# Decoder layer with routed experts on one core: first expert loads before the program's turn, cross layer norm in place, low weight halves all on VectorE

## The chip, the cores and the metric

One core of a Trainium2 chip runs the whole layer. The metric is the device time of one execution in microseconds, the median of the runs shown. A profile comes from one further execution and has its own time.

## What is computed

One post-norm decoder layer on x of 8 batches x 256 tokens x 256 features: causal self-attention with 16 heads, cross-attention to a context with a key mask, and a feed-forward of 8 experts of width 1024, of which each token uses two.

```python
x = _layernorm(x + _L0_attn_ref(x, w_qkv, w_out, bandha_gate))
x = _layernorm(x + _L0_xattn_ref(x, ctx, ctx, mask, Wq, bq, Wk, bk, Wv, bv, Wo, bo))
...
g = softmax(h @ Wr)
top2_w, top2_idx = top_k(g, 2)
hid = relu(einsum('bsh,ehf->bsef', h, W1))
expert_out = einsum('bsef,efh->bseh', hid, W2)
...
x = _layernorm(x + sum(top2_out * top2_w))
```

## The kernel before, in words

Two programs run one after the other, `attention` (L266) and `experts` (L1329), each a block of five engine programs; a barrier stands between them, so the second starts on all engines when the first has ended on all. Every wait is written by hand on named semaphores; there is no scheduler. `Router` (L110) holds what both use, `Stream` (L146) the buffers of one attention.

**Attention.** A loop of `B + 2` = 10 iterations (L377) pipelines three batches: iteration i does self-attention of batch i, the maxima of cross-attention of batch i-1 and the rest of cross-attention of batch i-2. An iteration has two halves of `H + LAG` = 21 steps. In each step PE computes scores of a head of one attention to find row maxima (L639, L643) and, five steps behind, the scores of the other attention's head, transposed, for the exponentials (L670, L674). Operands are split into three bf16 parts; SP stacks the parts by DMA (`stack`, L404: six copies of 128 KB), and PE needs the stack of a half before its first head. Where PE would idle ahead of it, it runs filler matmuls (`fill`, L617). The maxima's parts come by `stack_max` (L412).

In every half ScalarE's queue loads one 1 MB weight matrix of an expert into `stage` (`load_matrix`, L959, at step `MOVE` = 7), and VectorE finds its largest magnitude at step 16 (`measure`, L1222). From these come power-of-two scales (L1293 to L1300), so that weights can be used as a high and a low f16 half.

Cross layer norm writes `C.out` (L1151); SP copies it into `x2` (L476), GpSimd scatters its rows to the chosen experts' places in DRAM, `xs_d` (L581), PE transposes it for the router. VectorE's `route` (L1170) has the steps of the router: step 3 gives places and running counts, step 4 the slots and gate weights. After the loop VectorE makes the tables of tiles (L1307 to L1327): `rest` (first row behind each expert's last), `owner` (the expert of a tile) and `source` (its first row). SP writes zeros behind each expert's rows (L482 to L486), since a tile always takes 256 rows. Then the attention program ends on SP.

**Experts.** 23 tiles of 256 rows. PE per tile: four transposes of x (L1514), 48 matmuls for the hidden layer (`hidden`, L1526), 48 for the output of the tile before (`output`, L1538). Matmuls come as three products of high and low halves. Weights of a tile:

```python
act.activation(w1[:, j % 2, 0]..., raw1[:, j % 2], ACT.Identity, scale=scale[:, 0, j:j + 1])
dve.scalar_tensor_tensor(w1[:, j % 2, 1]..., raw1[:, j % 2], scale[:, 0, j:j + 1], w1[:, j % 2, 0]..., ALU.mult, ALU.subtract)
```

that is, ScalarE casts the high half (`high_w1` L1557, `high_w2` L1564), VectorE makes the low half of w_1 (`low_w1`, L1673). The low half of w_2 is made by GpSimd in two passes for tiles 0 to 17 (`POOL_TILES`, L1480 to L1486) and by VectorE for 18 to 22 (`low_w2`, L1680). VectorE also casts x (`evac_x`, L1651), makes the low half of the hidden layer (L1664) and copies y out (L1671). ScalarE applies ReLU and stores y to DRAM.

SP's queue order per tile is what couples them (L1453): w_1 of tile j+2 (waits for the low w_1 of j), w_2 of j+1 (waits for the low w_2 of j-1), then x of j+2. At the head of the experts' program VectorE makes the table of scales per tile, slots and factors (L1617 to L1649). When the used tiles' y are stored, GpSimd gathers each token's two rows (L1500), and VectorE and ScalarE add, normalise and hand the groups to SP for storing.

## Time and profile before

| | us |
|---|---|
| median of 3 runs | 893.89 |
| lowest, highest | 892.32, 895.65 |
| the profiled execution | 898.02 |
| its span | 896.3 |

| engine | busy us | share of the span |
|---|---|---|
| PE | 703.9 | 79% |
| VectorE (DVE) | 576.3 | 64% |
| ScalarE (ACT) | 367.1 | 41% |
| GpSimd (POOL) | 354.4 | 40% |

How to read it: a busy share is an average over stages that have different limits, so the windows view cuts the span into stretches. PEclk is the clock granted to PE, 1.00 for 2.4 GHz and 0.50 for 1.2 GHz; DMA is the mean busy share of 16 DMA engines. In the timeline a row has start, length, engine, line, operation and `out<-in`, and in brackets how long the engine was idle and what ended it; SPq and ACTq are the instructions that issue DMAs, PEld are weight loads. The buffer `raw<-w` is a load of expert weights, `xin<-sorted_x` one of a tile's rows. In the waits view a line has the total of us waited, the times, and the longest.

### The profile page before, as it was taken

The numbers are of one execution on the slowest core, as the hardware profiler recorded it, in microseconds if no ns is written. First come the engines' busy times: TensorE is split into PE (matmuls) and PEld (weight loads), VectorE is DVE, ScalarE is ACT, GpSimd is POOL, SyncE is SP. The second block draws the span as 40 slices with busy tenths as digits, with TensorE's granted clock in tenths as the row PEclk, the third lists the DMA queues.
The fourth block names the chain that finished last, engine by engine and source line by source line (L and its number), as shares of the span: only waits on it lengthen the run. The fifth ranks groups of instructions, "written<-read, shape, count | busy, mean of one in ns | idle before, by whom it ended". The sixth has DMA issues, their size and how long they took to land. (4 is left out here: it accounts for less than half of the span.)

```text
span 896.3 us, 16473 instructions
## 1 busy us (share of the span) xinstructions
PE 703.9 (79%) x6328; PEld 551.3 (62%) x6328; DVE 576.3 (64%) x1200; ACT 367.1 (41%) x617; POOL 354.4 (40%) x216
## 2 busy tenths in 40 slices
PE   3576788988888889889897775039999999999920
PEld 3445665766657657666565443029898888889810
DVE  7446566866877668667765262457786766678555
ACT  2032144434453444434534323036655655556213
POOL 6102220241122402411203011238999999960472
PEclk8769899999999999999999878559999999999965
DMA  8375758755776587546644400395756756768243
GB/s 181 66 149 107 114 86 113 128 114 68 138 135 110 108 115 131 116 67 134 121 89 134 57 16 22 130 310 171 279 189 239 272 198 235 243 239 283 72 144 114
DMA packets 101733, 128.57 MB, mean 143 GB/s; under 512 B 7672, under 2 KB 90520, under 8 KB 101656
## 3 DMA queue, kind: packets, MB, share of 16 engines
q1 hardware_dynamic: 80968, 95.54, 46.8%
q10 hardware_dynamic: 17616, 23.60, 9.0%
q0 software_dynamic: 3072, 8.39, 3.0%
q8 instruction: 50, 0.82, 0.4%
q14 instruction: 27, 0.22, 0.1%
HBM read 83.31 MB, written 16.53 MB: 111 GB/s over the span
## 5 line engine op out<-in xcount | busy, mean ns | idle before, releaser
L912 ACT ACTIVATE p<-ps 128x384 f32<-128x384 f32 (+1 forms) x256 | 132.3, 542 | 99.2 <-PE ps L675 49.9
L1526 PE MATMUL ph<-xTt,w 128*128 128x256 f16 x1104 | 126.3, 275 | 0.0
L1538 PE MATMUL py<-w,hid 128*128 128x256 f16 x1104 | 124.1, 273 | 0.0
L1067 DVE TENSOR_REDUCE cross_mx<-pm 128x2 f32<-128x512 f32 x128 | 84.2, 686 | 60.6 <-PE pm L639 60.6
L1526 PEld LDWEIGHTS ph<-xTt,w 128*128 128x128 f16 x1104 | 109.2, 99 | 13.2
L1538 PEld LDWEIGHTS py<-w,hid 128*128 128x128 f16 x1104 | 108.0, 98 | 12.5
L1484 POOL TENSOR_SCALAR raw<-raw,tile_scale 128x2048 f32<-128x2048 f32 x18 | 104.2, 5791 | 19.0 <-ACT w L1568 19.0
L1486 POOL TENSOR_TENSOR w<-raw,w 128x2048 f16<-128x2048 f32 x18 | 93.3, 5186 | 1.5
L1580 ACT ACTIVATE hid<-ph 128x512 f16<-128x512 f32 x92 | 54.6, 597 | 90.0 <-PE ph L1526 90.0
L1070 DVE TENSOR_REDUCE self_mx<-pm 128x3 f32<-128x384 f32 x128 | 68.2, 554 | 31.4 <-PE pm L644 30.2
L581 POOL DMA_INDIRECT sorted_x<-cross_out,slot x32 | 31.6, 987 | 142.3 <-DVE slot L1214 135.0
L1664 DVE SCALAR_TENSOR_TENSOR hid<-ph,hid 128x512 f16<-128x512 f32 x92 | 61.6, 688 | 38.6 <-ACT hid L1580 38.6
L1676 DVE SCALAR_TENSOR_TENSOR w<-raw,tile_scale,w 128x2048 f16<-128x2048 f32 x23 | 65.0, 2828 | 25.8 <-ACT w L1561 25.7
L643 PE MATMUL pm<-self_ks,self_qs 96*128 96x128 bf16 (+1 forms) x256 | 50.0, 252 | 30.3 <-DMA self_ks<-self_kp 18.4
L537 POOL CAST self_qp<-self_qf 128x512 bf16<-128x512 f32 x7 | 4.3, 612 | 158.9 <-DVE self_qf L1048 158.9
L639 PE MATMUL pm<-cross_ks,cross_qs 99*128 99x256 bf16 x256 | 50.6, 286 | 14.9 <-DMA cross_qs<-cross_qp 8.4
L670 PE MATMUL ps<-cross_qs,cross_ks 102*128 102x256 bf16 x256 | 47.7, 282 | 12.3 <-ACT p L912 11.8
L1561 ACT ACTIVATE w<-raw,tile_scale 128x2048 f16<-128x2048 f32 x23 | 45.9, 1995 | 26.6 <-DMA raw<-w 26.6
L674 PE MATMUL ps<-self_qs,self_ks 99*128 99x256 bf16 (+1 forms) x256 | 52.0, 262 | 5.2 <-DMA self_qs<-self_npT 3.4
L1568 ACT ACTIVATE w<-raw,tile_scale 128x2048 f16<-128x2048 f32 x23 | 46.0, 2000 | 23.3 <-DMA raw<-w 23.3
L1500 POOL DMA_INDIRECT yg<-sorted_y,slot x32 | 32.9, 1027 | 48.1 <-DMA sorted_y<-yt 38.7
L643 PEld LDWEIGHTS pm<-self_ks,self_qs 96*128 96x128 bf16 x256 | 24.4, 99 | 43.8 <-issue 21.4
(262 smaller groups left out, 1262.9 us busy)
## 6 DMA issues: line engine op xcount, KB each, us to landing
raw<-w SPq DMA_DIRECT2D x46, 1024.0 KB, 6.6
stage<-w ACTq DMA_DIRECT2D x16, 1024.0 KB, 6.1
self_qs<-self_qp SPq DMA_DIRECT2D x48, 128.0 KB, 7.4
cross_ks<-cross_kp SPq DMA_DIRECT2D x48, 128.0 KB, 5.4
cross_qs<-cross_qp SPq DMA_DIRECT2D x48, 128.0 KB, 4.8
xin<-sorted_x SPq DMA_DIRECT2D x23, 256.0 KB, 5.5
sorted_y<-yt ACTq DMA_DIRECT2D x23, 256.0 KB, 6.4
self_ks<-self_kp SPq DMA_DIRECT2D x42, 128.0 KB, 8.7
```

Of the source, the lines that this page charges most:

```text
L643: pe.matmul(bank[:, o:o + n], q[:, t * P:(t + 1) * P], k[:, 0:n], start=True, stop=False)
L674: pe.matmul(bank[:, o:o + n], k[:, t * P:(t + 1) * P], q[:, t * P:S], start=True, stop=False)
L912: act.activation(p[:, h % (2 * FOUR), 0:n], ps[:, h % 2, 0:n], ACT.Exp).then_inc(exp_done, 1)
L1067: last = dve.tensor_reduce(T.mx[:, :, h], bank.rearrange("p (t k) -> p t k", t=TT), X, ALU.max)
L1070: last = dve.tensor_reduce(T.mx[:, :, h], bank[:, 0:3 * P].rearrange("p (t k) -> p t k", t=3), X, ALU.max)
L1484: pool.tensor_scalar(raw2[:, u], raw2[:, u], scale[:, 1, j:j + 1], None, ALU.mult).then_inc(w2_scaled, 1)
L1486: pool.tensor_tensor(w2[:, j % 3, 1].rearrange("p k n -> p (k n)"), raw2[:, u], w2[:, j % 3, 0].rearrange("p k n -> p (k n)"), ALU.subtrac ...
L1526: last = pe.matmul(o, w1[:, u, a, k, f * P:(f + 1) * P], xT[:, u, b, k], start=(n == k == 0), stop=(n == len(PRODUCTS) - 1 and k == KT - 1))
L1538: last = pe.matmul(py[:, u, t * D:(t + 1) * D], hid[:, u, a, f, t * P:(t + 1) * P], w2[:, j % 3, b, f], start=(f == n == 0), stop=(f == FT ...
L1580: act.activation(hid[:, u, 0, 2 * f:2 * f + 2], ph[:, f].rearrange("p (f t) -> p f t", f=2), ACT.Relu)\
L1664: dve.scalar_tensor_tensor(hid[:, u, 1, 2 * f:2 * f + 2], ph[:, f].rearrange("p (f t) -> p f t", f=2), 0.0, hid[:, u, 0, 2 * f:2 * f + 2], ...
L1676: dve.scalar_tensor_tensor(w1[:, j % 2, 1].rearrange("p k n -> p (k n)"), raw1[:, j % 2], scale[:, 0, j:j + 1], w1[:, j % 2, 0].rearrange( ...
```

## The change

- `raw1`, `xin` and their semaphores move to `Router`, so that both programs hold them. In attention, `stage` and `raw` are views of `raw1`, and the source tiles of both streams are `xin`'s halves.
- SP's program of attention ends with loads of w_1 of tiles 0 and 1 and of x of tiles 0 and 1; the experts' SP program starts with w_2 of tile 0.
- `rest` is made after the seventh batch (step 4 of `route`, batch 6), and the zeros, now 512 rows for each expert, are issued in iteration 8. GpSimd's scatters of the last batch wait for them.
- Step 4 of `route` is cut in two: gate weights are step 5, which for the last batch comes after the tables. The scales are computed at the head of iteration 9, the tables of scales per tile in attention's program.
- Cross layer norm writes `x2`; its copy by SP and the waits of its writer go.
- `MOVE` is 0 (7 for the very first load). PE ends its attention program with 150 filler matmuls (`FILL_END`).
- In the experts' program GpSimd has no weight work. `low_w1` of tile 0 and its high half go by halves of k. The other tables (slots, used tiles, gates, factors) stand in VectorE's steps 2 to 5.

```diff
-POOL_TILES = 18
...
+FILL_END = 150
...
-MOVE = 7
+MOVE = 0
...
         self.wo = sb("wo", [P, KT, D], F32)
-        self.src = sb("src", [P, TT, D], F32)
+        self.src = R.xin[:, cross]
...
-        self.out = sb("out", [P, TT, D], F32)
+        self.out = None if cross else sb("out", [P, TT, D], F32)
...
-    stage = sb("stage", [P, KT * F], F32)
-    raw = sb("raw", [P, 4, KT, D], F32)
+    stage = R.raw1[:, 0]
+    raw = R.raw1[:, 1].rearrange("p (m k n) -> p m k n", m=4, k=KT)
...
-            if has(i, -2):
-                b = i - 2
-                wait(sp, C.ln_done, b + 1)
-                sp.dma_start(x2[:, bass.ds(b * TT, TT)], C.out[:]).then_inc(x2_written, 16)
             if has(i, -1):
                 stack_max(C, i - 1, 1 - odd)
+            if i == B:
+
+                sp.wait_ge(rest_ready, 1)
+                for e in range(E):
+                    row = sp.value_load(R.rest[0:1, e:e + 1], min_val=0, max_val=E * ROOM - TILE - S)
+                    sp.dma_start(R.xs_d[bass.ds(row, TILE + S)].rearrange("(n p) d -> p n d", p=P),
+                                 R.zeros[:].unsqueeze(1).to_broadcast((P, (TILE + S) // P, D))).then_inc(room_cleared, 16)
 
         schedule(iteration)
 
-        sp.wait_ge(rest_ready, 1)
-        for e in range(E):
...
-        sp.wait_ge(x2_written, 16 * B)
-        sp.wait_ge(mask_written, 16 * (3 + E))
+        sp.wait_ge(owner_ready, 1)
+        sp.wait_ge(largest_ready, 2 * E)
+        sp.wait_ge(placed, 5)
+
+        def load_first(j):
+            expert = sp.value_load(R.owner[0:1, j:j + 1], min_val=0, max_val=E - 1)
+            sp.dma_start(R.raw1[:, j].rearrange("p (k n) -> p k n", k=KT),
+                         w_1[bass.ds(expert, 1)].rearrange("o (k p) n -> p (o k) n", p=P))\
+              .then_inc(R.w1_in[j], 16)
+
+        load_first(0)
+        sp.wait_ge(source_ready, 1)
+        sp.wait_ge(scattered, 16 * TOP * TT * B)
+        for j in range(2):
+            row = sp.value_load(R.source[0:1, j:j + 1], min_val=0, max_val=E * ROOM)
+            sp.dma_start(R.xin[:, j], R.xs_d[bass.ds(row, TILE)].rearrange("(t p) d -> p t d", p=P))\
+              .then_inc(R.x_in[j], 16)
+            if j == 0:
+                load_first(1)
+        sp.wait_ge(mask_written, 16 * 3)
...
+                if i - 2 == B - 1:
+                    pool.wait_ge(room_cleared, 16 * E)
...
-                                                C.out[:, t], None).then_inc(scattered, 16)
+                                                x2[:, (i - 2) * TT + t], None).then_inc(scattered, 16)
...
         schedule(iteration)
+        pe.wait_ge(max_read, C.through(B - 1))
+        fill(pm[:, 0, 0:P], FILL_END)
...
-                if has(i, 0) and s == MOVE:
+                if has(i, 0) and s == (MOVE if i > 0 else 7):
...
-        load_x(0, 0)
-        load_w1(0)
-        load_w1(1)
         load_w2(0)
-        load_x(1, 1)
...
-        for j in range(POOL_TILES):
-            low_w2(j)
...
+            if j == 0:
+                high_w2(0)
             if j + 2 < NTILE:
                 high_w1(j + 2)
...
-        act.wait_ge(scale_ready, 1)
-        high_w1(0)
+        for k in range(KT):
+            wait(act, w1_in[0], 16)
+            act.activation(w1[:, 0, 0, k], raw1[:, 0, k * F:(k + 1) * F], ACT.Identity, scale=scale[:, 0, 0:1])\
+               .then_inc(w1_high, 1)
         high_w1(1)
-        high_w2(0)
...
-        low_w1(0)
-        low_w1(1)
+        for k in range(KT):
+            dve.wait_ge(w1_high, k + 1)
+            last = dve.scalar_tensor_tensor(w1[:, 0, 1, k], raw1[:, 0, k * F:(k + 1) * F], scale[:, 0, 0:1],
+                                            w1[:, 0, 0, k], ALU.mult, ALU.subtract)
+        last.then_inc(w1_low, 1)
         evac_x(0, 0)
...
                 evac_x(j + 1, 1 - u)
+            if j == 0:
+                low_w1(1)
             low_hidden(j, u)
+            if j == 0:
+                low_w2(0)
             if j + 2 < NTILE:
                 low_w1(j + 2)
-            if POOL_TILES <= j + 1 < NTILE:
+            if j in (2, 3, 4, 5):
+                (slots, used_tiles, gates, factors)[j - 2]()
+            if j + 1 < NTILE:
                 low_w2(j + 1)
```

How the change moves the instructions, at two places. First SP's queue at the end of attention and the head of the experts' program, before (the last of eight stores of zeros, four rows each, then the program's turn):

```order
L484 TENSOR_LOAD rest
L484 ISA x2
L485 ISA
L485 DMA sorted_x<-zeros 128x2x256
L259 UNCONDITIONAL_BRANCH [waits mask_written,x2_written]
L1423 UNCONDITIONAL_BRANCH [waits barrier_Pool_Activation_PE_DVE_SP_release]
L1443 TENSOR_LOAD source
L1443 ISA x2
L1444 ISA
L1444 DMA xin<-sorted_x 128x2x256
```

and now, from the first load of a weight:

```order
L503 DMA raw<-w 128x2x1024
L511 TENSOR_LOAD source [waits scattered,source_ready]
L511 ISA x2
L512 ISA
L512 DMA xin<-sorted_x 128x2x256
L502 TENSOR_LOAD owner
L502 ISA x2
L503 ISA
L503 DMA raw<-w 128x2x1024
L511 TENSOR_LOAD source
L511 ISA x2
```

Behind these come the issue of x of tile 1, the end of the attention program and the wait for the barrier, and then w_2 of tile 0:

```order
L512 ISA
L512 DMA xin<-sorted_x 128x2x256
L269 UNCONDITIONAL_BRANCH [waits mask_written]
L1462 UNCONDITIONAL_BRANCH [waits barrier_Pool_Activation_PE_DVE_SP_release]
L1474 TENSOR_LOAD owner
```

The zeros now stand inside iteration 8, directly ahead of the first load in SP's queue, and the four first loads stand ahead of the barrier, three of them behind the wait for the scatters.

Second, VectorE's first instructions of the experts' program behind its tables, before:

```order
L1676 SCALAR_TENSOR_TENSOR w<-raw,tile_scale,w 128x2048 [waits w1_high,dve_chain2]
L1676 SCALAR_TENSOR_TENSOR w<-raw,tile_scale,w 128x2048 [waits w1_high]
L1655 TENSOR_SCALAR xTt<-pt 128x512 [waits t_done]
L1657 SCALAR_TENSOR_TENSOR xTt<-pt,xTt 128x512 [waits x_high]
L1655 TENSOR_SCALAR xTt<-pt 128x512 [waits t_done]
```

and now, at the very start of its program:

```order
L1711 SCALAR_TENSOR_TENSOR w<-raw,tile_scale,w 128x1024 [waits w1_high] x2
L1677 TENSOR_SCALAR xTt<-pt 128x512 [waits t_done]
L1679 SCALAR_TENSOR_TENSOR xTt<-pt,xTt 128x512 [waits x_high]
L1677 TENSOR_SCALAR xTt<-pt 128x512 [waits t_done]
L1679 SCALAR_TENSOR_TENSOR xTt<-pt,xTt 128x512 [waits x_high]
L1698 SCALAR_TENSOR_TENSOR w<-raw,tile_scale,w 128x2048 [waits w1_high]
L1686 SCALAR_TENSOR_TENSOR hid<-ph,hid 128x512 [waits relu_done] x4
L1705 SCALAR_TENSOR_TENSOR w<-raw,tile_scale,w 128x2048 [waits w2_high]
L1698 SCALAR_TENSOR_TENSOR w<-raw,tile_scale,w 128x2048 [waits w1_high]
L1705 SCALAR_TENSOR_TENSOR w<-raw,tile_scale,w 128x2048 [waits w2_high]
```

The low half of the second w_1 (L1698) comes behind the casts of x of both tiles, and the step of tile 0 holds two low halves of w_2 (L1705).

## Rows read from the trace of the kernel before

**Rows 1.** Page part 4, the chain that ended last, shares of the span by line.
```profile
POOL raw L1484 10%; POOL w L1486 9%; POOL yg L1500 3%; PE ph L1526 3%; PE py L1538 2%; DMA raw<-w 1%; DMA xin<-sorted_x 1%; ACT w L1561 0%; ACT y L1599 0%; DVE y L1722 0%; PE pt L1514 0%; DMA yg<-sorted_y,slot 0%; DVE w L1676 0%; DMA sorted_y<-yt 0%; ACT w L1568 0%
```

**Rows 2.** Windows: length, busy us (count) PE PEld DVE ACT POOL, PEclk, DMA, GB/s.
```profile
536.00:566.00 30.00, 16.94 (x126) 9.52 (x126) 7.21 (x28) 10.32 (x21) 3.98 (x4) 0.82 0.07 27
566.00:581.20 15.20, 0.02 (x1) 0.00 (x0) 5.94 (x33) 0.00 (x0) 3.89 (x5) 0.50 0.49 173
606.00:829.60 223.60, 220.19 (x2002) 196.14 (x2001) 162.22 (x166) 128.86 (x123) 188.49 (x35) 1.00 0.69 235
790.00:835.00 45.00, 44.45 (x408) 39.78 (x406) 38.37 (x37) 25.23 (x25) 9.77 (x2) 1.00 0.68 235
```

**Rows 3.** Groups by line, 640 to 788 us, then the last one from 790 to 835.
```profile
L1484 POOL TENSOR_SCALAR raw<-raw,tile_scale 128x2048 f32<-128x2048 f32 x13 | 76.8, 5906 | 0.0
L1486 POOL TENSOR_TENSOR w<-raw,w 128x2048 f16<-128x2048 f32 x14 | 74.1, 5295 | 1.2
L1676 DVE SCALAR_TENSOR_TENSOR w<-raw,tile_scale,w 128x2048 f16<-128x2048 f32 x14 | 43.9, 3135 | 15.7 <-ACT w L1561 15.7
...
L1676 DVE SCALAR_TENSOR_TENSOR w<-raw,tile_scale,w 128x2048 f16<-128x2048 f32 x4 | 9.4, 2350 | 3.4 <-ACT w L1561 3.4
```

**Rows 4.** Timeline of PE and of SP's queue in the expert stage.
```profile
606.01 0.60 PE L1514 MATMUL pt<-ident,xin 128*128 128x128 f32 x4
...
616.93 0.60 PE L1514 MATMUL pt<-ident,xin 128*128 128x128 f32 x4
...
628.63 0.66 PE L1514 MATMUL pt<-ident,xin 128*128 128x128 f32 x4 [0.62 <-DMA xin<-sorted_x]
...
829.60 0.60 PE L1514 MATMUL pt<-ident,xin 128*128 128x128 f32 x4
...
622.89 0.38 SPq L1444 DMA_DIRECT2D xin<-sorted_x  x1
```

**Rows 5.** Timeline of all engines at the turn from attention to experts.
```profile
565.82 0.19 PE L738 MATMUL cross_pp<-chosen,all_ones 128*128 128x8 bf16 x2
...
570.04 8.86 SPq L485 DMA_DIRECT2D sorted_x<-zeros  x8
...
570.27 0.34 DVE L1317 TENSOR_REDUCE owner_f<-passed 128x23 f32<-128x184 f32 x1
...
571.38 0.96 POOL L581 DMA_INDIRECT sorted_x<-cross_out,slot  x1 [0.30 <-issue]
...
581.15 0.20 POOL L1474 MEMSET ident<- 128x128 f32 x1 [8.81 <-POOLq L259]
...
581.88 0.42 SPq L1444 DMA_DIRECT2D xin<-sorted_x  x1
...
583.09 1.53 SPq L1428 DMA_DIRECT2D raw<-w  x2
...
584.86 1.09 PE L1514 MATMUL pt<-ident,xin 128*128 128x128 f32 x4 [18.84 <-DMA xin<-sorted_x]
...
589.44 2.00 ACT L1561 ACTIVATE w<-raw,tile_scale 128x2048 f16<-128x2048 f32 x1 [26.06 <-DMA raw<-w]
...
591.55 4.80 DVE L1676 SCALAR_TENSOR_TENSOR w<-raw,tile_scale,w 128x2048 f16<-128x2048 f32 x2 [4.17 <-ACT w L1561]
...
598.71 7.46 PE L1526 MATMUL ph<-xTt,w 128*128 128x256 f16 x48
```

**Rows 6.** Half turn of an attention iteration, and PE's wait list, 76 to 530 us.
```profile
263.43 3.79 SPq L410 DMA_DIRECT2D cross_qs<-cross_qp  x6
...
268.33 1.09 ACT L912 ACTIVATE p<-ps 128x512 f32<-128x512 f32 x2 [0.31 <-PE ps L670]
...
PE pm L639 <- DMA cross_qs<-cross_qp: 8.4, 5, 3.0
```

**Rows 7.** Two runs of filler matmuls on PE, at either clock.
```profile
503.85 2.40 PE L620 MATMUL pm<-tri_qk,identb 128*128 128x128 bf16 x40
...
531.48 2.74 PE L620 MATMUL cross_pp<-tri_qk,identb 128*128 128x128 bf16 x24 [0.46 <-ACT cross_npT L923]
```

More of the change, by code:

```diff
@@ L143, with __init__ @@
 class Stream:
-    def __init__(self, nc, ctx, name, cross):
+    def __init__(self, nc, ctx, R, name, cross):
         def sb(n, shape, dt):
@@ L1170, in route @@
         def route(b, step):
-            first = {0: 0, 1: 1, 2: 6, 3: 9, 4: 11}[step]
+            first = {0: 0, 1: 1, 2: 6, 3: 9, 4: 11, 5: 13}[step]
             c = Steps(dve, route_chain, 15, b)
@@ L1214, in route @@
                 dve.tensor_copy(slot[:], slot_f[:]).then_inc(slot_ready, 1)
+            if step == 4 and b == B - 2:
+                dve.tensor_tensor(R.rest[:], R.run[:], R.room[:], ALU.add).then_inc(rest_ready, 1)
+            if step == 5:
                 for k in range(TOP):
@@ L1507, in _ @@
         pe.wait_ge(tables_ready, 1)
+        for _ in range(FILL_START):
+            pe.matmul(ph[:, 3, 0:P], identf[:], identf[:], start=True, stop=True)
         def transpose(j, u, i):
@@ L1634, in _ @@
-        for u in range(2):
-            c.link(dve.tensor_reduce(stores_f[:, u:u + 1], used[:, bass.ds(u, (NTILE + 1 - u) // 2, step=2)],
-                                     X, ALU.add))
-        c.link(dve.tensor_scalar(stores[:], stores_f[:], 16.0, None, ALU.mult))
-        dve.tensor_copy(slot[:], slot_f[:]).then_inc(slot_ready, 1)
-        c.link(dve.tensor_tensor(gs[:], wk[:, 0], wk[:, 1], ALU.add))
-        c.link(dve.reciprocal(gs[:], gs[:]))
-        c.link(dve.tensor_tensor(wk[:], wk[:], over(gs[:].unsqueeze(1), (P, TOP, NT)), ALU.mult))
@@ new lines, in used_tiles, with gates @@
+        def used_tiles():
+            c.link(dve.tensor_tensor(used[:], tile_no[:], over(behind[:, E - 1:E], (P, NTILE)), ALU.is_lt))
+            for u in range(2):
+                c.link(dve.tensor_reduce(stores_f[:, u:u + 1], used[:, bass.ds(u, (NTILE + 1 - u) // 2, step=2)],
+                                         X, ALU.add))
+            c.link(dve.tensor_scalar(stores[:], stores_f[:], 16.0, None, ALU.mult))
+            dve.tensor_copy(slot[:], slot_f[:]).then_inc(slot_ready, 1)
+        def gates():
+            c.link(dve.tensor_tensor(gs[:], wk[:, 0], wk[:, 1], ALU.add))
+            c.link(dve.reciprocal(gs[:], gs[:]))
+            c.link(dve.tensor_tensor(wk[:], wk[:], over(gs[:].unsqueeze(1), (P, TOP, NT)), ALU.mult))
+            c.link(dve.scalar_tensor_tensor(unscale[:], R.unscale[:, :, 0], 1.0 / X_SCALE, R.unscale[:, :, 1],
+                                            ALU.mult, ALU.mult))
```

136 lines of the change are left out of this document (64 added, 72 removed).

## The prediction

> **What bounds the kernel now.** I read the chain that ended last first, then the windows by stage, then PE's own timeline in the last stage, and last the turn between the two programs. The chain [rows 1] names GpSimd: its two passes over the low half of w_2 hold 10% and 9% of the span. Read alone, that promises much: 18 tiles x (5.9 + 5.3) us [rows 3] would go away. The windows correct it [rows 2]: from 606.0 to 829.6 us PE is busy 220.2 of 223.6 us at clock 1.00, and GpSimd 188.5. So two engines run neck and neck there, and what GpSimd holds up is only what PE loses. PE's timeline prices that [rows 4]. The transposes of a tile open each step; 606.01 to 616.93 is a step without a wait, 10.92 us. From 616.93 to 829.60 there are 19 steps in 212.67 us, 11.19 each. The excess, 212.67 - 19 x 10.92 = 5.2 us, shows as waits for rows of x (0.62 us at 628.63), whose load stands in SP's queue behind the w_2 load, which waits for GpSimd's low half.
>
> The larger loss is the turn [rows 5]. PE's last routing matmul is at 565.8, the first hidden-layer matmul at 598.7: 33 us with almost nothing on PE, at clock 0.50 [rows 2]. In it SP issues eight stores of zeros (570.0 to 578.9), the experts' program is let in at 581.15, the loads are issued from 581.88, and ScalarE can start on w_1 at 589.44.
>
> **The change part by part.** Times are on the profiled execution, span 896.3 us, 898.0 us as a whole, which is 4.1 above the median of 893.89; I take the difference from either alike.
>
> 1. Zeros cleared earlier. The eight stores of the room behind each expert's rows go to iteration 8, after the seventh batch's routing, and are twice as long (4 MB in all). GpSimd's last four scatters now wait for them. What hides them is the idle stretch from 536 to 566, DMA busy 0.07 [rows 2]: at the 173 GB/s of the stretch behind it 4 MB take 24 us. Behind them in SP's queue stand only the new first loads. If that cover failed, the last scatter would slip by the overrun, at most some 5 us. Cost nothing.
>
> 2. First loads before the barrier. The path is now the last scatter: its issue ends at 572.3 [rows 5]. From the end of SP's last store's issue (578.9) to the release (581.15) are 2.25 us, which I take for landing and barrier: landed at 574.6. SP needs 0.73 us to the first issue (581.15 to 581.88) and 1.15 to 1.21 for each next one: rows of x at 575.3, second w_1 at 576.5, second x at 577.7, done at 578.1. Release at about 578.4, 2.75 us earlier. The first w_1, issued when the owner table is there (owner sums at 570.3 before, now about 1.4 us earlier), is home by then: 6.35 us (583.09 to 589.44) from about 570.3. Bounds: 576 (landing in 1 us) and 583 (below).
>
> 3. From the release to the first hidden matmul. Before: 17.56 us. Now ScalarE halves w_1 into two casts of 1.0 us (2.00 for the whole), VectorE follows with halves of 1.2 (2.35 for the whole), and VectorE's 20 small table instructions at the experts' head are gone (the scale table is made ahead of the barrier, beside SP's loads). 0.1 + 1.0 + 0.1 + 2.4 = 3.6 us to the low half, at 582.0. From the end of VectorE's low halves to the first hidden matmul were 596.35 to 598.71, 2.4 us (x cast, x low, transposes): 584.4. The second rows of x, behind a second w_1 in the same queue, land at 576.5 + 6.35 + about 1 = 583.9, which gives 584.0 to 585.5. I take 584.7: **14.0 us** gained (8 to 17).
>
> 4. PE fillers. 150 matmuls of 128 columns stand at the end of PE's attention program, from 566.0. They cost 114 ns each at the low clock (24 in 2.74 us) and 60 at the high one (40 in 2.40 us) [rows 7]. Tile 0 took 7.3 us (598.71 to 606.01) where the hidden part of a warm step takes about 5.2, half a step less the transposes: 2.1 us lost at half speed are 4.1 us until the clock rose. So 4.3 us of fillers at the low rate, 38 of them, and 112 x 0.06 = 6.7: done at 577.0, before SP. No cost, and no gain either: PE then sits idle for most of 7 us again, and the clock stood at 0.50 where PE had little to do [rows 2], so I let tile 0 run cold as before.
>
> 5. First steps. VectorE now has both low halves of tiles 0 and 1 to make. Low w_2 of tile 0 comes 7.3 (tile 0 cold) + 0.7 (ReLU) + 2.0 + 2.35 us after tile 0 starts, 12.5 with gaps; only then SP may load w_2 of tile 2 (0.73) and x of tile 3 (1.15), landing 5.74 us later (622.89 to 628.63 [rows 4]): 20.1 us. Before, tile 3's transposes came 18.22 us after tile 0 (598.71 to 616.93). **1.9 us lost** (0 to 4).
>
> 6. All low halves by VectorE. It loses nothing to GpSimd's reads: an L1676 of 128x2048 took 3.1 us on average beside GpSimd and 2.35 without [rows 3]. With both low halves on it, 790 to 835 us shows VectorE 38.4 of 45 us busy and PE 44.4 of 45 [rows 2], that is 9.3 us of VectorE in a step of 10.92. This is the steady state the change makes of all 23 tiles. Four steps get some 1.1 us of table work each, which still fits. **5.2 us** gained (4 to 5.2, and -3 in the rival).
>
> 7. Attention's own part. Cross layer norm writes x2 directly: eight 256 KB copies and their issues on SP go, and with them SP's wait for that layer norm, behind which stood only the stack of maxima; none is on PE's path. The scale computation (0.9 us of VectorE) moves into VectorE's idle time at the start of the last iteration. The measuring loads move to the start of each half. 0 (+7 to -2).
>
> 8. Gathers and end: the same 66.7 us.
>
> Sum: -14.0 + 1.9 - 5.2 = -17.3. 898.0 becomes 880.7; the median becomes **876.6 us**.
>
> **A rule against it.** The half turn [rows 6] shows the cross queries' stack issued from 263.4 to 267.2, PE waiting for such stacks 8.4 us in all, 3.0 at most, and ScalarE free for the moved load at 269.4, after its last exponentials of the half. From issue to landing a load takes 2 us and more (2.98 for the first x [rows 5]), so its bytes flow when the stack is nearly through. The Trainium skill, in "DMA: Bandwidth & Descriptors", section on queues, rings and completion order, says that a DMA engine takes its queues in turn, packet by packet. By it a load from ScalarE's queue shares the engines with what is left of SP's stack, which is the second case of rival (a); no row here has the two meet at that place.
>
> **Rivals.**
> (a) The moved load meets the stack. 1 MB ahead of the first cross scores in each of 7 iterations; if a whole landing of 6.35 us were added, 44 us slower, net +27 (921). It decides from 17.3 + 4.5 = 21.8 us, 3.1 per iteration, that is half a load. Against: the order of issue above. A full miss 4%. Second case: the last 1 us of the stack's bytes, shared evenly with the load, takes 2, so 1 us in each iteration, 884: 8%.
> (b) VectorE becomes the bound: if its low halves took 3.1 us also without GpSimd, a step needs 9.3 + 2 x 0.78 = 10.9 us plus its gaps, about 11.2, and the 5.2 us stay lost: 882. The 2.35 in the last tiles speaks against it. 6%.
> (c) The fillers stay cold and end at 566.0 + 17.1 = 583.1, after SP: release 4.7 us later, 881. 8%.
> (d) The fillers keep the clock up into tile 0: 2 us more, 874.5. 12%.
> (e) The early loads gain only the barrier's 2.75 us because the loads behind them (w_2, x) arrive too late for PE: 888. 5%.
> The forecast itself 57%.
>
> **How the numbers follow.** With fewer than 2 in 10 outside, the range runs from (d) with the early ends of 2 and 3, 869, to (a)'s small case and (c) with some loss, 886. No change within 0.5% (4.5 us, about what a measurement of this kernel can tell) needs 889.4 to 898.4, only (e) with further loss or half of (a): 5%. Slower 4%, faster 91%.
>
> **What would show it.** SP's zeros between 536 and 560; fillers ending near 577; release near 578.4; first hidden matmul near 584.7; transposes of tile 3 near 605, then 10.92 us apart; L1676's successor at 2.35 us throughout; PE's wait for cross queries still near 8 us. A PE wait for cross queries over 3 us in most iterations, low halves over 3 us, or a hidden matmul after 590 would prove me wrong.

## The result and the profile after

The changed kernel takes **886.63 us** (median of 6 runs, 884.48 to 889.22), the kernel before beside it 893.62 (6 runs, 892.32 to 895.65): ratio 0.9919, 95% interval 0.9897 to 0.9942. So it is faster by 7.0 us, where I had forecast 17.3, and it lies 0.6 us above the range. The sign was right, the size was not.

The profiled execution took 886.64 us, span 884.9, which is its median. The one of before, at 898.02, lay 4.4 above its median, so the two profiles differ by 11.4 us and the medians by 7.0. I keep both in sight below.

First the chain of work that ended last, in the changed kernel (shares of the span by line):

```profile
PE 25%; POOL 3%; DVE 1%; issue 1%; DMA 1%; ACT 1%; SPq 0%; POOLq 0%; ACTq 0%
PE ph L1550 13%; PE py L1562 11%; POOL yg L1521 3%; PE pt L1538 1%; DMA xin<-sorted_x 1%; ACT y L1626 0%; DVE y L1753 0%; DMA yg<-sorted_y,slot 0%; DVE w L1711 0%; DVE w L1705 0%; DMA sorted_y<-yt 0%; ACT w L1592 0%; DVE fst L1758 0%; POOLq L272 0%; ACT w L1617 0%
```

PE has taken the place that GpSimd had in [rows 1]. The windows of the turn, of the first tiles and of the steady steps (columns as in [rows 2]) show it too:

```profile
566.00:569.50 3.50, 0.45 (x4) 0.36 (x5) 2.52 (x13) 0.22 (x1) 0.00 (x0) 0.50 0.00 0
569.50:581.00 11.50, 10.94 (x154) 10.76 (x154) 6.67 (x32) 0.00 (x0) 3.88 (x4) 0.78 0.43 138
581.00:591.00 10.00, 1.47 (x6) 1.10 (x7) 3.77 (x4) 4.19 (x3) 0.50 (x2) 0.69 0.73 245
591.00:611.00 20.00, 18.76 (x152) 15.72 (x150) 16.11 (x15) 12.93 (x13) 0.00 (x0) 0.90 0.77 269
611.00:818.60 207.60, 207.46 (x1900) 186.82 (x1901) 178.13 (x190) 118.18 (x115) 0.00 (x0) 1.00 0.72 244
```

From 611.0 to 818.6 us PE is busy 207.46 of 207.60 us; in the like stretch before it was 220.2 of 223.6. Its timeline gives the steps, where [rows 4] had 212.67 us from tile 3 to tile 22:

```profile
611.14 0.66 PE L1538 MATMUL pt<-ident,xin 128*128 128x128 f32 x4 [1.03 <-DMA xin<-sorted_x]
...
622.11 0.60 PE L1538 MATMUL pt<-ident,xin 128*128 128x128 f32 x4
...
818.61 0.60 PE L1538 MATMUL pt<-ident,xin 128*128 128x128 f32 x4
```

207.47 us for 19 steps, 10.92 each. The low halves behind it, from the groups by line (count, busy us, mean ns):

```profile
L1705 DVE SCALAR_TENSOR_TENSOR w<-raw,tile_scale,w 128x2048 f16<-128x2048 f32 x23 | 54.0, 2348 | 2.5 <-ACT w L1592 2.4
L1698 DVE SCALAR_TENSOR_TENSOR w<-raw,tile_scale,w 128x2048 f16<-128x2048 f32 x22 | 51.7, 2350 | 19.7 <-ACT w L1585 19.7
```

The turn, from the timeline of all engines (before: [rows 5]):

```profile
569.51 0.19 PE L767 MATMUL cross_pp<-chosen,all_ones 128*128 128x8 bf16 x2
569.57 10.87 PE L649 MATMUL pm<-tri_qk,identb 128*128 128x128 bf16 x150
...
573.81 0.41 SPq L503 DMA_DIRECT2D raw<-w  x1
...
575.06 1.00 POOL L611 DMA_INDIRECT sorted_x<-x,slot  x1 [0.30 <-issue]
...
582.07 0.39 SPq L512 DMA_DIRECT2D xin<-sorted_x  x1
...
585.21 0.20 POOL L1508 MEMSET ident<- 128x128 f32 x1 [9.15 <-POOLq L269]
...
585.51 2.19 ACT L1617 ACTIVATE w<-raw,tile_scale 128x1024 f16<-128x1024 f32 x2 [18.45 <-PEq L269]
...
591.52 7.10 PE L1550 MATMUL ph<-xTt,w 128*128 128x256 f16 x48
```

From PE's last routing matmul to the first hidden-layer matmul are 22.0 us now, 32.9 before (565.82 to 598.71). In it SP stands from 573.81 to 582.07: it waits for the last scatter, issued at 575.06.

And a place I had not looked at at all, the first microseconds. GpSimd in the kernel before:

```profile
0.80 0.20 POOL L494 MEMSET identf<- 128x128 f32 x1 [0.29 <-POOLq L1765]
1.50 0.29 POOL L495 TENSOR_SCALAR_AFFINE_SELECT identf<-identf 128x128 f32<-128x128 f32 x1 [0.50 <-POOL identf L494]
```

and GpSimd and PE in the changed kernel:

```profile
0.81 0.20 POOL L522 MEMSET identf<- 128x128 f32 x1 [0.29 <-POOLq L1796]
10.58 0.28 POOL L523 TENSOR_SCALAR_AFFINE_SELECT identf<-identf 128x128 f32<-128x128 f32 x1 [9.56 <-issue]
10.99 2.50 PE L800 MATMUL pm<-identf 128*128 128x128 f32 x10 [10.99 <-POOLq L525]
```

The same two instructions, and between them GpSimd is idle for 9.56 us without a semaphore to wait for. The identity matrix they make is what PE's first instruction needs, so the whole kernel starts 9.1 us late.

The sum of the two profiles, by stretch:

| stretch | before | after | change | forecast |
|---|---|---|---|---|
| start to GpSimd's second instruction | 1.5 | 10.6 | +9.1 | 0 |
| from there to the last routing matmul | 564.3 | 558.9 | -5.4 | 0 |
| to the first hidden-layer matmul | 32.9 | 22.0 | -10.9 | -14.0 |
| to tile 3's transposes | 18.2 | 19.6 | +1.4 | +1.9 |
| to tile 22's transposes | 212.7 | 207.5 | -5.2 | -5.2 |
| to the end of the span | 66.7 | 66.3 | -0.4 | 0 |

### The profile page after: what moved, and what is told of

The parts are those of the page before. It is cut to its first block and busy times, and to the rows that moved or that the text cites. A ratio compares the mean times of both kernels' runs of the same rounds, so it can differ in the third digit from the quotient of the medians.

```text
span 884.9 us, 16726 instructions
## 1 busy us (share of the span) xinstructions
PE 708.3 (80%) x6478; PEld 560.2 (63%) x6478; DVE 599.5 (68%) x1219; ACT 364.4 (41%) x618; POOL 156.3 (18%) x180
## 3 DMA queue, kind: packets, MB, share of 16 engines
q1 hardware_dynamic: 81864, 95.54, 48.4%
## 5 line engine op out<-in xcount | busy, mean ns | idle before, releaser
L943 ACT ACTIVATE p<-ps 128x384 f32<-128x384 f32 (+1 forms) x256 | 131.7, 543 | 97.6 <-PE ps L704 48.4
L1686 DVE SCALAR_TENSOR_TENSOR hid<-ph,hid 128x512 f16<-128x512 f32 x92 | 60.0, 685 | 14.2 <-ACT hid L1604 14.2
L1698 DVE SCALAR_TENSOR_TENSOR w<-raw,tile_scale,w 128x2048 f16<-128x2048 f32 x22 | 51.7, 2350 | 19.7 <-ACT w L1585 19.7
L699 PE MATMUL ps<-cross_qs,cross_ks 102*128 102x256 bf16 x256 | 48.4, 286 | 12.0 <-ACT p L943 11.7
L611 POOL DMA_INDIRECT sorted_x<-x,slot x32 | 31.7, 991 | 139.7 <-DVE slot L1246 132.4
L1705 DVE SCALAR_TENSOR_TENSOR w<-raw,tile_scale,w 128x2048 f16<-128x2048 f32 x23 | 54.0, 2348 | 2.5 <-ACT w L1592 2.4
L703 PE MATMUL ps<-self_qs,self_ks 99*128 99x256 bf16 (+1 forms) x256 | 49.9, 254 | 6.2 <-DMA self_qs<-self_npT 3.4
L673 PE MATMUL pm<-tri_qk,identb 128*128 128x128 bf16 x256 | 50.7, 227 | 0.0
L1592 ACT ACTIVATE w<-raw,tile_scale 128x2048 f16<-128x2048 f32 x23 | 45.8, 1991 | 1.2 <-DMA raw<-w 1.2
L1585 ACT ACTIVATE w<-raw,tile_scale 128x2048 f16<-128x2048 f32 x22 | 43.9, 1994 | 0.9 <-DMA raw<-w 0.9
L704 PE MATMUL ps<-tri_kq,identb 128*128 128x128 bf16 x256 | 43.9, 226 | 0.0
```

What stands on the lines that cost most here:

```text
L943: act.activation(p[:, h % (2 * FOUR), 0:n], ps[:, h % 2, 0:n], ACT.Exp).then_inc(exp_done, 1)
L1686: dve.scalar_tensor_tensor(hid[:, u, 1, 2 * f:2 * f + 2], ph[:, f].rearrange("p (f t) -> p f t", f=2), 0.0, hid[:, u, 0, 2 * f:2 * f + 2], ...
L1698: dve.scalar_tensor_tensor(w1[:, j % 2, 1].rearrange("p k n -> p (k n)"), raw1[:, j % 2], scale[:, 0, j:j + 1], w1[:, j % 2, 0].rearrange( ...
L1705: dve.scalar_tensor_tensor(w2[:, j % 3, 1].rearrange("p k n -> p (k n)"), raw2[:, j % 2], scale[:, 1, j:j + 1], w2[:, j % 3, 0].rearrange( ...
```

## The experiments

Eighteen kernels in five groups; before and the kernels of a group ran on one chip, and before's median there was 894.6 (b_dve, the three a_), 895.5 (g_tick, g_memset, g_tail, g_pool), 895.0 (b_inplace, g_affine, best1, best2), 894.6 (g_ts_early, g_tt_late, g_pair_tail) and 895.1 us (b_dve_tt, tt_again, tt_move7). Medians of different groups are compared less closely than those of one. "Start" is the start of GpSimd's second instruction, "attention" the time from there to the last slot cast, "T3" from that cast to tile 3's transposes, all in us.

| kernel | median (runs) | start | attention | T3 |
|---|---|---|---|---|
| before | 893.62 (6) | 1.50 | 565.6 | 49.8 |
| changed | 886.63 (6) | 10.58 | 560.2 | 40.3 |
| b_dve | 898.80 (5) | 9.34 | 563.9 | 49.7 |
| a_move7 | 886.63 (10) | 8.75 | 560.8 | 40.3 |
| a_nofill | 884.95 (4) | 9.96 | 557.8 | 38.6 |
| a_w1late | 886.94 (4) | 9.10 | 557.8 | 40.1 |
| g_tick | 879.43 (4) | 1.50 | 559.0 | 40.7 |
| g_memset | 883.57 (5) | 10.15 | 568.0 | 40.3 |
| g_tail | 884.75 (4) | 9.53 | 560.5 | 39.0 |
| g_pool | 895.81 (10) | 1.50 | 559.4 | 48.4 |
| b_inplace | 894.16 (12) | 1.50 | 563.7 | 49.0 |
| g_affine | 886.06 (9) | 9.93 | 559.2 | 40.5 |
| best1 | 877.16 (6) | 1.50 | 559.2 | 40.3 |
| best2 | 874.33 (6) | 1.50 | 559.5 | 36.9 |
| g_ts_early | 885.23 (3) | 9.56 | 558.9 | 40.1 |
| g_tt_late | 877.75 (3) | 1.50 | 556.7 | 40.2 |
| g_pair_tail | 878.09 (3) | 1.49 | 560.4 | 40.3 |
| b_dve_tt | 890.67 (12) | 1.50 | 560.8 | 50.0 |
| tt_again | 877.33 (5) | 1.50 | 561.1 | 40.3 |
| tt_move7 | 877.65 (6) | 1.50 | 559.0 | 40.4 |

From tile 3 to tile 22 every kernel with all low halves on VectorE took 207.4 to 207.5 us.

### Low halves alone, on the kernel before

```diff
-POOL_TILES = 18
+POOL_TILES = 0
...
             low_hidden(j, u)
+            if j == 0:
+                low_w2(0)
```

> The kernel before, with all low halves of w_2 made by VectorE (GpSimd's share of 18 tiles set to none) and nothing else changed. Theory: steps of 10.92 us from tile 3 on, so 5.2 us less than before, and up to 1.9 us lost on the first steps: median 888 to 891 against 893.6. Rival, VectorE becomes the bound: steps of 11.2 us or more, median 893 or above. Apart from that GpSimd's second instruction, 9.6 us late in the changed kernel (it started at 10.58 us instead of 1.50): if the late start comes from GpSimd having no tensor work in the experts' program, it shows here too and the median is 9 us higher, 897 to 900; if it comes from something else in the change, it starts at 1.5 us here.

898.80 us, ratio to before 1.0033 (1.0012 to 1.0054). The steps came as forecast, 207.42 us for 19, and the 1.9 us that I had allowed for the first steps were not lost here (T3 49.7, before 49.8). And the late start came with them: 9.34 us. So one edit, taking GpSimd's work away, carries both the gain and the loss, and alone it makes the kernel slower.

### Measuring loads, fillers and the first load of w_1

```diff
-MOVE = 0
+MOVE = 7
```

> The changed kernel with the measuring loads back at step 7 of each half. In the changed kernel the iterations of attention take 59.0 us, before they took 59.2 and 60.1 in turn. Theory: the earlier load is what shortened them, since VectorE's search for the largest magnitude no longer comes late: periods go back to 59.2 and 60.1, median 4 us higher, 890 to 891. Rival: the cross layer norm without its copy, or a different clock in those executions, shortened them: periods stay at 59.0 and the median within 1 us of 886.6.

The medians are the same, 886.63 us. PE's wait for cross queries, on which rival (a) rested, is 8.6 us here and 8.4 before; in the changed kernel it is this:

```profile
PE pm L668 <- DMA cross_qs<-cross_qp: 8.3, 5, 2.7
```

```diff
-FILL_END = 150
+FILL_END = 0
```

> The changed kernel without the 150 filler matmuls at the end of PE's attention program. Theory: they end at 580.4 us, before SP is done at 584.8, and PE is idle for 5.6 us after them, so tile 0 runs at the low clock with or without them (7.1 us for its 48 matmuls): median within 1 us of 886.6. Rival: the clock rises earlier in the experts' program because of them: without them the first two tiles are slower, 888 to 890.

884.95 us, 1.7 lower, just beyond what was expected and with four runs from 881.1 to 888.6: no gain from the fillers, if anything a small loss. Tile 0's 48 matmuls took 6.86 us without them and 7.10 with them, and began at a granted clock of 0.50 in both; at 1.00 they take 5.40 (tile 1). What differs is the scatter: SP went on 5.65 us behind the last scatter's issue instead of 7.0, and in the eleven other kernels with the fillers and the load ahead it was 6.5 to 7.2.

```diff
-        load_first(0)
         sp.wait_ge(source_ready, 1)
         sp.wait_ge(scattered, 16 * TOP * TT * B)
+        load_first(0)
```

> The changed kernel with the first load of w_1 issued behind the wait for the scatters instead of ahead of it. In the changed kernel the last scatter's issue ended at 576.06 us and SP could go on only at 581, 5 us later, where I had reckoned 2.3. Theory: the 1 MB of w_1, in flight from 574 to 579, holds up the scatters' rows: here SP goes on within 2.5 us of the last issue, the four loads are issued from 578.5 on, the release comes 2 us earlier, w_1 lands as late as before, median within 1 us of 886.6. Rival: a scatter takes 5 us from issue to landing by itself: then SP goes on at the same time, everything behind is later by one issue and by the whole landing of w_1, 3 us, median 889 to 890.

886.94 us. SP went on 4.1 us behind the start of the last scatter's issue (571.13 to 575.23), not 7.0; that is 3.1 behind its end, where the expectation allowed 2.5. The share of the DMA queues shows why. In the changed kernel from 574 to 578 us, and from 578 to 581 us (q0 carries the scatters, q1 is SP's; packets, MB, share of 16 engines):

```profile
q1 hardware_dynamic: 213, 0.87, 75.9%
q0 software_dynamic: 48, 0.13, 9.2%
```

```profile
q0 software_dynamic: 96, 0.26, 22.6%
q1 hardware_dynamic: 59, 0.18, 14.8%
q8 instruction: 1, 0.02, 2.0%
```

With w_1 late, from 570 to 574 us:

```profile
q0 software_dynamic: 144, 0.39, 28.0%
q8 instruction: 1, 0.02, 1.6%
```

The 48 packets of q0 in the first stretch belong to the second scatter, issued at 572.53. The last two scatters' 96 packets run only when the 1 MB of w_1 is nearly through. The early load costs the path 2.9 us, and what it wins is gone with it: ScalarE starts 14.7 us behind the last slot cast in the changed kernel, 13.4 with w_1 late. These 1.3 us do not reach the median either: with w_1 late PE waits 1.2 us for the rows of tile 2, and T3 is 40.1 against 40.3. The 4.1 that stay are what I had forecast from issue to issue (571.38 to 575.3, 3.9 us); the load ahead of it I had not priced.

### What makes GpSimd start late

The first seven kernels here are the changed kernel with something more on GpSimd.

```diff
+        pool.wait_ge(w2_low, 18)
+        c.link(pool.tensor_scalar(spare[:], identf[:], 2.0, None, ALU.mult))
+        c.link(pool.tensor_tensor(spare[:], spare[:], identf[:], ALU.subtract))
```

> The changed kernel, with two small GpSimd instructions more in the experts' program (a TENSOR_SCALAR and a TENSOR_TENSOR of 128x128 into a spare tile, once the low w_2 of tile 17 is made, near 790 us). In five profiles the second instruction of GpSimd started at 1.5 us where the experts' program had tensor work on GpSimd (before) and at 8.8 to 10.6 us in the four kernels without it. Theory A, the late start depends on GpSimd having run tensor code late in the execution before: it starts at 1.5 us here, median 8 to 9 us under the changed kernel, 878 to 879. Theory B, it depends on how many instructions GpSimd's program has: two more change nothing, start near 9 us, median 886.6.

Start at 1.50, 879.43 us. Two instructions of half a microsecond near 767 us, off every path, take 7.2 us off the changed kernel's median, which is from another chip; against g_memset and g_tail, beside it on its own chip, it is 4.1 and 5.3 us.

```diff
+        for _ in range(36):
+            c.link(pool.memset(spare[:], 0.0))
```

> The changed kernel, with 36 MEMSETs of a spare 128x128 tile more on GpSimd in the experts' program, as many instructions as the change took away from it, and none of the kind taken away. Theory A (the kind of work decides): still a late start near 9 us, median 886.6. Theory B (the number of instructions decides): start at 1.5 us, median 878 to 879.

Start at 10.15. The number of instructions is not it. (The median, 883.57, is of five runs; the profiled one took 894.36, its attention 568.0.)

```diff
+        c.link(pool.memset(spare[:], 0.0))
+        c.link(pool.affine_select(out=spare[:], in_=spare[:], compare_op=ALU.not_equal, fill=1.0, base=0,
+                                  pattern=[[-1, P]], channel_multiplier=1))
```

> The changed kernel, with a MEMSET and a TENSOR_SCALAR_AFFINE_SELECT of a spare 128x128 tile on GpSimd behind its last gather, that is as the last instructions of GpSimd in an execution; they are off the path to the end. The instruction that starts late is of this kind. Theory A in its sharper form, the code of an instruction stays in a small store from one execution to the next unless other code displaces it: start at 1.5 us, median 878 to 879. Rival: a late start has nothing to do with the end of the execution before, still near 9 us and 886.6.

Start at 9.53: a miss for the idea that the late instruction's own kind has to be fresh. The same two lines at g_tick's place:

> The changed kernel, with a MEMSET and a TENSOR_SCALAR_AFFINE_SELECT of a spare tile on GpSimd ahead of its gathers, near 790 us, at the place where a TENSOR_SCALAR and a TENSOR_TENSOR cured the late start. Theory A, the kind of instruction decides: start near 9 us, median 886. Theory C, any tensor instruction late in the program but ahead of the gathers does it: start at 1.5 us, median 878 to 880.

Start at 9.93, so the kind decides. Which kind, and whether it must be late:

```diff
+        setup.link(pool.tensor_scalar(R.spare[:], identf[:], 2.0, None, ALU.mult))
```

> The changed kernel, with one TENSOR_SCALAR of a spare 128x128 tile more, near the start of attention (17 us), behind the late instruction itself. All kernels that started GpSimd in time have this kind of instruction, and none of the late ones has; a TENSOR_TENSOR stands in all of them, in attention. Theory D, it is enough that the program has a TENSOR_SCALAR on GpSimd anywhere: start at 1.5 us, median 878 to 880. Theory A, it has to run late, so that its traces are there when the next execution starts: start near 9 us, 886.

Start at 9.56: a TENSOR_SCALAR at the head of attention does nothing.

```diff
+        pool.wait_ge(w2_low, 18)
+        c.link(pool.tensor_tensor(spare[:], identf[:], identf[:], ALU.add))
```

> The changed kernel, with one TENSOR_TENSOR of a spare tile more on GpSimd near 790 us, ahead of the gathers, and no TENSOR_SCALAR. If the kind TENSOR_SCALAR alone counts, start near 9 us and median 886; if a two-operand tensor instruction late in the program is enough, 1.5 us and 878 to 880.

Start at 1.50, 877.75 us: one TENSOR_TENSOR is enough. Last, the pair of g_tick behind the last gather:

> The changed kernel, with the TENSOR_SCALAR and the TENSOR_TENSOR of g_tick behind the last gather instead of ahead of the first. Theories A and D both give a start at 1.5 us and 878 to 880. If the gathers have to follow (what stands last is of no use, as with the AFFINE_SELECT in g_tail), start near 9 us and 885 to 887.

Start at 1.49, 878.09 us, and here the trace shows where the time went. GpSimd's timeline behind its last gather:

```profile
868.33 0.57 POOL L1525 TENSOR_SCALAR spare<-ident 128x128 f32<-128x128 f32 x1 [7.57 <-issue]
868.98 0.47 POOL L1526 TENSOR_TENSOR spare<-spare,ident 128x128 f32<-128x128 f32 x1
```

The idle stretch without a releaser has moved from the start of the kernel to its end, where nobody waits. Another one stands in every profile, ahead of the partition all-reduce of attention's last iteration (here before's), 5.6 to 6.3 us long:

```profile
526.88 0.39 POOL L575 PARTITION_ALL_REDUCE largest_all<-largest  x1 [5.56 <-issue]
```

The instruction listings agree. A bare ISA row stands on GpSimd ahead of its first AFFINE_SELECT and ahead of the all-reduce in all kernels; in before, g_tick, g_tt_late and g_pair_tail a third one stands ahead of the first tensor instruction behind the all-reduce, and in the kernels that start late there is none. In before:

```
L1484 ISA
L1484 TENSOR_SCALAR raw<-raw,tile_scale 128x2048
```

A test of that reading on the other kernel, before with b_dve's edit and one TENSOR_TENSOR near 780 us:

> The kernel before, with all low halves of w_2 made by VectorE (as b_dve, 898.8 us) and one TENSOR_TENSOR of a spare tile on GpSimd behind the low w_2 of tile 17. Theory E, GpSimd holds the code of one group of instructions at a time: the all-reduce near 520 us brings in its own (5.6 to 6.3 us idle ahead of it in every profile), and the first tensor instruction behind it must bring the old one back; where an execution has none, the next execution pays at its start. So here the start is at 1.5 us, b_dve's 7.8 us come back, 5.2 us are gained in the steps: median 889 to 891, 4 to 6 us under before. Rival: the low halves on VectorE are worth less in the median than in the profile: 892 to 895.

890.67 us, start at 1.50, ratio to before 0.9950 (0.9927 to 0.9972): 4.4 us faster than before, where b_dve was 4.2 slower. So with the start in time the low halves on VectorE are a gain in the median too, of the size of the 5.2 us in the steps.

### GpSimd's half of the work put back

```diff
+        for j in range(18):
+            low_w2(j)
         pool.wait_ge(slot_ready, 1)
...
-            if j + 1 < NTILE:
+            if 18 <= j + 1 < NTILE:
                 low_w2(j + 1)
```

> The changed kernel with the low halves of w_2 of tiles 0 to 17 back on GpSimd in two passes, as before; all other parts of the change stay. Theory: the start of GpSimd at 1.5 us again, 9 us gained, and the steps at 11.19 us in the mean again, 5.2 us lost, the first steps as fast or slower by up to 2 us: median 882 to 885. Rival, the late start is not from GpSimd's work: 891 to 893.

895.81 us, 11 us above the top of what I expected. The start was at 1.50 again, but 8 us went on the first tiles and 10 on the steps (217.5 us from tile 3 to tile 22). PE's waits from 580 to 800 us:

```profile
PE pt L1552 <- DVE xTt L1693: 8.8, 4, 3.5
PE py L1576 <- POOL w L1521: 6.8, 1, 6.8
```

The change lets tile 0's matmuls start before w_2 is split at all, and GpSimd's two passes over tile 0 (591.85 to 601.65 us) then hold up the first output; it also puts table work on VectorE in steps 2 to 5, and from 650 to 700 us VectorE is busy 48.8 of 50 us there while PE is busy 45.2. As I read it, the early start depends on VectorE's faster low half, so the two parts of the change are not independent; no run takes the table work alone away.

### Attention

```diff
-                wait(sp, C.ln_done, b + 1)
-                sp.dma_start(x2[:, bass.ds(b * TT, TT)], C.out[:]).then_inc(x2_written, 16)
...
-                    end(C, b, s, ((x2_written, 16 * b), (x2T_full, b), (scattered, 16 * TOP * TT * b)))
+                    end(C, b, s, ())
...
-                last = dve.tensor_scalar(T.out[:, t],
+                done = x2[:, b * TT + t] if T.cross else T.out[:, t]
+                last = dve.tensor_scalar(done,
```

> The kernel before, with one part of the change: cross layer norm writes x2, SP's eight copies and its wait for that layer norm go. Measured as the start of the last slot cast less the start of GpSimd's second instruction, attention took 565.6 and 563.9 us without this part (before, b_dve) and 557.8 to 560.8 in six kernels with it, with the measuring loads at either place. Theory: this part shortened attention, 558 to 561 us here, median 3 to 5 us below before, 889 to 891. Rival: it was worth nothing, as I had forecast, and the rest is scatter between executions: 563 to 566, median within 1.5 us of before.

894.16 us against 894.98, ratio 0.9986 (0.9950 to 1.0023), attention 563.7: worth nothing that shows. Then the loads once more, in a pair on one chip:

> The kernel of g_tt_late once more, as the partner of tt_move7 on this chip: 877 to 879, last slot cast 557 to 559 us behind GpSimd's second instruction.

> The kernel of g_tt_late with the measuring loads at step 7 of each half again. In the profiles the time from the first slot cast to the sixth was 292.5 to 294.7 us in nine of the ten kernels with the loads at step 0 (298.6 in one) and 296.3 to 297.4 in four with step 7. Theory: the earlier loads are worth 3 to 4 us in the middle of attention: median 3 us above tt_again, 880 to 882. Rival: what is gained there is given back elsewhere in attention: medians within 1.5 us of each other.

877.33 and 877.65 us: the place of the measuring loads is worth nothing either. In tt_again the first slot cast to the sixth took 296.0 us, so my split of the profiles by that number did not hold. Attention took 560.8 to 565.6 us in the four kernels made from before (itself among them) and 556.7 to 568.0 in the sixteen made from the changed one, and b_dve_tt, with none of attention's edits, had 560.8. So a single profile does not tell much here, and the medians tell more. Start, T3, steps and end hardly move from one execution to the next; when their differences are taken off the difference to before on the same chip, what is left is attention's. In the seven kernels from the changed one that start at 1.5 us and have all low halves on VectorE, 1.7 to 3.1 us are left (tt_again: 17.75 - 9.5 - 5.2 = 3.05); in b_dve_tt and b_inplace, nothing (-0.6 and -1.0). So some 2 to 3 of the 5.4 us in the table of stretches belong to the change, by this estimate, and the rest is scatter. Which part of it brings them stays open: neither the layer norm in place nor the moved loads do so alone, and the earlier zeros, the shared buffers and the moved computation of scales were not tried alone.

### Two better versions

best1 is the changed kernel with g_tick's pair, `FILL_END = 0` and w_1 late.

> The changed kernel with the two small GpSimd instructions of g_tick, the first load of w_1 behind the wait for the scatters and no fillers at the end of PE's attention program. g_tick alone is at 879.4. From the last slot cast to ScalarE's first cast of w_1 the changed kernel takes 14.7 us, the one without the early load 13.4. Theory, the gains add up: 878. Rival, the landing of w_1 is what both have last, so nothing is gained on g_tick: 879 to 880.

best2 splits the first load and lets the experts' program in earlier:

```diff
+        def load_half(k):
+            sp.dma_start(R.raw1[:, 0, k * F:(k + 1) * F],
+                         w_1[bass.ds(expert, 1), k * P:(k + 1) * P].rearrange("o p n -> p (o n)")).then_inc((R.first_in, R.w1_in[0])[k], 16)
...
-        load_first(0)
+        load_half(0)
         sp.wait_ge(source_ready, 1)
+        row = sp.value_load(R.source[0:1, 0:1], min_val=0, max_val=E * ROOM)
         sp.wait_ge(scattered, 16 * TOP * TT * B)
+        load_half(1)
+        sp.dma_start(R.xin[:, 0], R.xs_d[bass.ds(row, TILE)].rearrange("(t p) d -> p t d", p=P))\
+          .then_inc(R.x_in[0], 16)
...
+        load_w1(1)
+        load_x(1, 1)
         load_w2(0)
```

> As best1, but the first half of w_1 of tile 0 (512 KB) is loaded ahead of the wait for the scatters and the second half directly behind it, then x of tile 0; the other first loads stand behind the barrier again, so SP lets the experts' program in three issues earlier. Theory: half the load holds up the scatters' rows by about half of 3 us, ScalarE can cast the first half of w_1 at 11.5 us behind the last slot cast, the second at 14.2; the first hidden-layer matmul comes 17.7 us behind the last slot cast instead of 20.7 (changed kernel) and 19.4 (w_1 late): median 876 to 878. Rival: the second w_1 and second x now come too late for tile 1, and the gain is given back there: 879 or above.

877.16 and **874.33 us**, ratios to before 0.9806 (0.9753 to 0.9860) and 0.9789 (0.9742 to 0.9835). In best1 SP went on 3.3 us behind the last scatter's issue, but its gains did not add up as the theory had it: T3 is 40.3, as in the changed kernel, because PE then waits 1.9 us for the rows of tile 2 and takes 7.07 us instead of 5.40 for the next 48 matmuls. Its 877.16 is about what the cure of the start gives alone (877.33 to 879.43 in five kernels with early load and fillers), so the number came as forecast and the theory behind it did not.

In best2 SP went on 3.5 us behind the last scatter's issue: the half load cost 0.2 us, not the 1.5 that I had expected. ScalarE cast the first half 9.5 us behind the last slot cast and the second at 11.4 (expected 11.5 and 14.2), and the first hidden-layer matmul came at 17.35 (expected 17.7). So ScalarE was 2 to 2.8 us ahead of the plan and PE only 0.35: VectorE had the low half of w_1 ready at 574.80, but PE waited 3.1 us, until 577.42, for the rows of tile 1, whose load now stands behind the barrier. T3 is 36.9 us, 3.4 less than in best1, which is the step from 877 to 874. ScalarE and PE in best2, the last slot cast being at 560.98:

```profile
570.43 1.15 ACT L1622 ACTIVATE w<-raw,tile_scale 128x1024 f16<-128x1024 f32 x1 [13.21 <-PEq L270]
...
572.34 1.15 ACT L1622 ACTIVATE w<-raw,tile_scale 128x1024 f16<-128x1024 f32 x1 [0.77 <-DMA raw<-w]
...
578.33 7.07 PE L1555 MATMUL ph<-xTt,w 128*128 128x256 f16 x48
```

## Why the prediction was wrong, step by step

- **The missing step.** No step spoke of GpSimd's start. Step 6 took GpSimd out of the experts' program and priced only what VectorE gains. It costs 9.1 us in the profile. In the medians the kernels with the cure lie 7.2 to 9.3 us under the changed one (886.63 less 879.43, 877.75, 877.33, on different chips) and 4.1 to 7.5 us under kernels with the late start on their own chip. That is the larger part of the 10 us by which I was too low. The evidence lay open: an idle stretch of 5.56 us ahead of the all-reduce, and an ISA row gone from GpSimd's listing. I had read that listing for tensor work only.
- **Step 2, first loads before the barrier.** "The path is now the last scatter" was right. The term "landed at 574.6" failed: it put SP's first issue 3.9 us behind the last scatter's. Undisturbed it comes 3.3 to 4.1 us behind, but 7.0 with 1 MB of w_1 issued at the same moment, and that load I had counted as a gain only ("home by then"). With half that load ahead, in best2, it is 3.5. The release came 14.4 us behind the last slot cast instead of 11.3, the whole of step 3's shortfall.
- **Step 3.** Its own chain held: 6.3 us from the release (585.21) to the first hidden matmul (591.52), reckoned 6.3. The 14.0 us became 10.9. With the late start this put the first hidden matmul behind 590, one of the signs that I had named.
- **Step 4, fillers.** 10.87 us for 150, reckoned 11.0; they ended at 580.4, before SP, and tile 0 began at a granted clock of 0.50 with and without them, so neither (c) nor (d) came. What I missed is that without them the scatters were through 0.8 to 1.4 us sooner.
- **Step 5.** 1.4 us lost, reckoned 1.9.
- **Step 6.** The gain of 5.2 us and the 2.35 us of a low half are exact, and so is the fall of rival (b).
- **Step 1.** The zeros were issued from 540.4 to 553.2 and gone at 556, inside the idle stretch. No cost, as said.
- **Step 7.** I said 0; the medians leave 1.7 to 3.1 us gained, by an estimate and without a known source. Rival (a) did not come in either case. The rule of the Trainium skill that I set against the change ("DMA: Bandwidth & Descriptors", section on queues, rings and completion order), queues served in turn, packet by packet, is not what the scatters met: their 96 packets ran from 578.4 us on, when the load ahead, running from 574.8, was nearly through.
- **Rival (e)** named 888, close to what came, but by a turn that gains 2.75 us; it gained 10.9, so the nearness is chance.
- **The range.** The bounds took in the errors of the steps I had, not a step I did not have. The change against the kernel before in medians is -7.0; the steps I had sum, with their measured sizes, to -10.9 + 1.4 - 5.2 = -14.7; with attention's 1.7 to 3.1 and the late start of 9.1 that gives -7.3 to -8.7.

## What to carry to other kernels

When the last work of a kind leaves an engine, ask what else that work did for it, here bringing code back under a wait that nobody saw; an idle stretch without a releaser is a price that can move onto the path. A load issued early is not free if it goes out between a small transfer's issue and its landing on the path: split it or let the small one go first. And read the listing for every row that goes, not only for those with a name.

## What was not expected of the hardware

- GpSimd idles 5.6 to 6.3 us ahead of a partition all-reduce and 7.6 us ahead of the next TENSOR_SCALAR behind it; without such an instruction, 7.7 to 9.6 us ahead of its second instruction in the next execution. That one execution sets the start of the next is read from runs in which the only difference lies at 767 or at 868 us and the effect at 1.5 us; it is not shown by an execution behind one of another kernel. The compiled program has no reload row ahead of the gathers, MEMSET and AFFINE_SELECT behind the all-reduce, and the AFFINE_SELECT at 585.65 us ran after 0.23 us of idle time.
- 96 packets of 4 KB and less of an indirect scatter, issued within 1.3 us of a 1 MB load on another queue, ran behind it, 3 us late. With 512 KB ahead, in best2, SP went on only 0.2 us later than with none (3.5 against 3.3).
- Where PE's 150 fillers were in the program, SP went on 0.8 us (best1 against a_w1late) and 1.4 us (a_nofill against changed) later behind the last scatter. In the two kernels with fillers whose queues are shown, one 16 KB instruction packet falls into that stretch; whether it is the cause was not tried.
